# Graph network kernel, spread stage: the running offsets are added by TensorE in the sum of counts, and VectorE copies one row on

## What was changed

A new tile `run` of one row and 50 values holds the running offsets. TensorE starts the sum in `psr` with a product of a row of ones and `run`, which puts the offset into all 128 lanes and all nine groups of 50 columns. VectorE multiplies `psr` by the one-hots directly and copies the ninth group of lane 0 to `run` for the next step; at the end of the first half of the edges it copies the second half's offsets in its place. Both adjacency one-hot operations that stood between VectorE's dependent ones now stand behind the product and the copy, in one place.

```diff
--- before.py
+++ after.py
@@ -761,6 +761,7 @@
         pre = [ps(ctx, f"preS{h}", [P, 2, 2 * C], fp32) for h in range(2)]
         psr = ps(ctx, "psr", [P, 512], fp32)
         psa = [ps(ctx, f"psa{r}", [P, 512], fp32) for r in range(2)]
+        run = sb(ctx, "run", [1, HB], fp32)
         cleared, v, begun = sem(ctx, "ohpad"), sem(ctx, "v_spread"), sem(ctx, "scatter_begun")
         ea_in = [sem(ctx, f"ea_in{j}") for j in range(2)]
         ea_kept = sem(ctx, "ea_kept")
@@ -932,7 +933,7 @@
 
         @block.vector
         def _(eng):
-            steps = 2
+            steps = 1
 
             def hots(b, s):
                 j = s % 2
@@ -957,21 +958,20 @@
                 j = s % 2
                 count = Count()
 
-                def own(ins, k):
-
-                    ins.then_inc(v, count.up() and 1)
-                    between(k)
-                    eng.wait_ge(v, t * steps + count.n)
-
                 wait(eng, sent[s], b * 16 * K)
                 eng.tensor_copy(rows[s][:, :, LO:DOT], m["ends"][:, span(t * K, K), :])
                 eng.wait_ge(ranked, t + 1)
-                own(eng.tensor_tensor(
-                    ranks[:, :, :], psr[:, 0:K * HB].rearrange("p (k h) -> p k h", h=HB),
-                    m["base"][:, h, None, :].to_broadcast([P, K, HB]), ALU.add), 0)
-                eng.tensor_tensor(m["base"][:, h, :], m["base"][:, h, :],
-                                  psr[:, K * HB:(K + 1) * HB], ALU.add).then_inc(summed, 1)
-                own(eng.tensor_tensor(ranks[:, :, :], ranks[:, :, :], oh[j][:, 0:K, :], ALU.mult), 1)
+                wait(eng, idx_ready, t)
+                eng.tensor_tensor(ranks[:, :, :], psr[:, 0:K * HB].rearrange("p (k h) -> p k h", h=HB),
+                                  oh[j][:, 0:K, :], ALU.mult).then_inc(v, count.up() and 1)
+                if isinstance(b, int) and b == cut - 1 and s == NR_BUF - 1:
+                    following = m["base"][0:1, 1, :]
+                else:
+                    following = psr[0:1, K * HB:(K + 1) * HB]
+                eng.tensor_copy(run[:, :], following).then_inc(summed, 1)
+                for k in range(2):
+                    between(k)
+                eng.wait_ge(v, t * steps + count.n)
                 assert count.n == steps
                 with nc.allow_low_precision(reason="one whole number under 2**24 in each sum"):
                     eng.tensor_reduce(idx[s][:, :], ranks[:, :, :], AX.X, ALU.add).then_inc(idx_ready, 1)
@@ -1061,6 +1061,7 @@
             for j in range(2):
                 eng.memset(oh[j][:, K, :], 0.0).then_inc(cleared, 1)
             eng.memset(degm[:, :, :], 0.0).then_inc(deg_kept, 1)
+            eng.tensor_copy(run[:, :], m["base"][0:1, 0, :]).then_inc(cleared, 1)
             hots(0, 0)
             windows(0, 0)
             adj(0, 0, 0)
@@ -1156,8 +1157,10 @@
                 t = step(b, s)
                 eng.wait_ge(oh_ready, t + 1)
                 wait(eng, summed, t)
+                eng.matmul(psr[:, 0:(K + 1) * HB].rearrange("p (k h) -> p k h", h=HB), m["onesf"][0:1, :],
+                           run[:, None, :].to_broadcast([1, K + 1, HB]), start=True, stop=False, skip_group_check=True)
                 eng.matmul(psr[:, 0:(K + 1) * HB], m["tri"][:, :], oh[j][:, :, :].rearrange("p k h -> p (k h)"),
-                           start=True, stop=False, skip_group_check=True)
+                           start=False, stop=False, skip_group_check=True)
                 for d in range(1, K + 1):
                     mm = eng.matmul(psr[:, d * HB:(K + 1) * HB], m["onesb"][:, :],
                                     oh[j][:, 0:K + 1 - d, :].rearrange("p k h -> p (k h)"),
@@ -1231,7 +1234,7 @@
                 for u in range(2):
                     one(2 * i + u, u)
 
-            eng.wait_ge(cleared, 2)
+            eng.wait_ge(cleared, 3)
             turn(0, 0)
             count(0, 0)
             rounds(eng, NB // 2, two)
```

## The computation

```python
x_i, x_j = x[i], x[j]                                   # 6250 x 64 table, 206250 edges
out_i = softplus(concat([x_i, edge_attr]) @ W).reshape(-1, 4, 64)
out_j = softplus(concat([x_j, edge_attr]) @ W).reshape(-1, 4, 64)
alpha = softplus((concat([out_i, out_j]) * att).sum(-1))
...  # batch norm, segment softmax over i
aggr = segment_sum(out_j * alpha[:, :, None], i, 6250)
x = layernorm(x + aggr.mean(1) + bias)
x = layernorm(x + relu(gcn_conv(gcn_conv(x, src, dst, W1, b1), src, dst, W2, b2)))
```

## Where the time went without the edit

| | |
|---|---|
| median of 3 runs | 6497.93 us (6479.2 to 6511.68) |
| the profiled execution's own time | 6488.39 us |
| its span in the profile | 6486.7 us |
| TensorE (PE) busy | 4808.3 us, 74% |
| VectorE (DVE) busy | 4936.2 us, 76% |
| ScalarE (ACT) busy | 3977.8 us, 61% |
| GpSimd (POOL) busy | 3911.5 us, 60% |
| mean granted TensorE clock | 0.897 of full speed |

### One profiled run, no edit

The page is one execution under the profiler, slowest core; times in us unless marked ns, Lnnn a source line. Parts: engine busy times, 40 slices in busy tenths (PEclk is TensorE's granted clock), DMA queues, the critical chain, the costliest instruction groups (busy, mean ns, idle before and its releaser), DMA issues. The chain is left out here.

```text
span 6486.7 us, 158407 instructions
## 1 busy us (share of the span) xinstructions
PE 4808.3 (74%) x31074; PEld 3080.5 (47%) x31124; DVE 4936.2 (76%) x21988; ACT 3977.8 (61%) x10577; POOL 3911.5 (60%) x5381
## 2 busy tenths in 40 slices
PE   1466665767666666665999999999938888886699
PEld 0233333434333333333555555555525555554699
DVE  6577777778787777774999999999976767677333
ACT  3355554555555555554999999999967777776100
POOL 1266667667777766675666666666637777776000
PEclk8588888888888888887999999999969999998799
DMA  8755555555555555554333333333317777775698
GB/s 223 239 186 188 187 181 182 188 185 191 180 179 172 183 180 169 178 181 150 72 73 72 72 74 74 73 73 72 73 51 216 214 217 216 214 216 168 260 360 344
DMA packets 1161939, 1090.78 MB, mean 168 GB/s; under 512 B 750004, under 2 KB 1023523, under 8 KB 1142980
## 3 DMA queue, kind: packets, MB, share of 16 engines
q1 hardware_dynamic: 1033656, 684.89, 38.3%
q0 software_dynamic: 88560, 320.26, 13.2%
q10 hardware_dynamic: 39580, 84.01, 3.5%
HBM read 658.14 MB, written 430.64 MB: 168 GB/s over the span
## 5 line engine op out<-in xcount | busy, mean ns | idle before, releaser
L916 POOL DMA_INDIRECT rows<-rowS,idx x1616 | 1861.7, 1152 | 851.4 <-issue 458.8
L1203 PE MATMUL psa<-one_c,one_s 128*128 128x392 bf16 x2352 | 598.9, 368 | 730.9 <-DVE one_s L995 372.4
L2445 PE MATMUL psm<-msg,onem 128*128 128x260 f32 x3648 | 919.5, 394 | 215.7 <-issue 180.7
L1714 DVE CUSTOM_DVE_ANT_0 junk<-bufh,attb 128x64 bf16<-128x64 f32 x5472 | 1053.1, 239 | 14.4 <-ACT bufh L1762 6.3
L987 DVE TENSOR_TENSOR one_c<-ioc,pairS 128x1176 bf16<-128x1176 f16 x784 | 600.0, 765 | 493.0 <-remote 355.0
L2366 POOL TENSOR_TENSOR msg<-oj,heads 128x512 f32<-128x512 f32 x760 | 796.0, 1070 | 221.0 <-DMA oj<-rows 185.7
L2445 PEld LDWEIGHTS psm<-msg,onem 128*128 128x128 f32 x3648 | 649.7, 190 | 485.2 <-issue 409.8
L1090 ACT ACTIVATE lgS<-preS 128x1024 f32<-128x1024 f32 x404 | 412.9, 1022 | 745.2 <-remote 406.0
L1802 PE MATMUL pre<-P3h,oneT 128*128 x5472 | 756.6, 274 | 0.0
L1679 POOL TENSOR_SCALAR one<-io128b,side 128x128 bf16<-128x128 bf16 x912 | 693.1, 760 | 67.3 <-DMA side<-rows 40.9
L2378 ACT ACTIVATE dist_m<-io,sums_lanes 128x128 f32<-128x128 f32 x1368 | 499.2, 396 | 302.7 <-PE psm L2445 274.6
(11 more groups left out here) (308 smaller groups left out, 9500.0 us busy)
## 6 DMA issues: line engine op xcount, KB each, us to landing
oj<-rows SPq DMA_DIRECT2D x912, 256.0 KB
adj<-adj SPq DMA_DIRECT2D x70, 1568.0 KB, 10.0
adj<-cnts ACTq DMA_DIRECT2D x49, 1568.0 KB
side<-rows SPq DMA_DIRECT2D x912, 69.0 KB, 2.2
bufh<-rows SPq DMA_DIRECT2D x912, 64.0 KB, 2.2
eaS<-in_edge_attr_dram SPq DMA_DIRECT2D x201, 256.0 KB
low<-dlow SPq DMA_DIRECT2D x202, 252.0 KB
adj_early<-adj SPq DMA_DIRECT2D x28, 1568.0 KB, 8.3
```

The source lines that it names most:

```text
L916: eng.indirect_dma_start(out=m["rows"][h], out_offset=bass.IndirectOffsetOnAxis(ap=idx[s][:, k:k + 1], axis=0), in_=rows[s][:, k, :], in_o ...
L1203: mm = eng.matmul(psa[r][:, 0:z.GC], one_s[r][:, k, :], one_c[r][:, k, :], start=(k == 0), stop=(k == GT - 1))
L1714: ins = eng.tensor_tensor_reduce(junk[q][:, k * H + h, 0, :], buf[j][:, k, 1, h * D:(h + 1) * D], attb[:, 1, h, :], 1.0, 0.0, ALU.mult, AL ...
L2445: mm = eng.matmul(psm[j][:, 0:C + H], one[q][:, k, :], msg[q][:, k, :], start=(k == 0), stop=(k == UT - 1))
```

## Measured

New time over old: 0.9978, so close to no change.

The changed kernel takes 6468.78 us (median of 42 runs, 6436.5 to 6502.74) against 6481.6 us for the kernel before (42 runs, 6456.3 to 6511.68). The ratio is 0.9978, 95% interval 0.9968 to 0.9989: 14 us of 6480. It is a gain clear of noise, but inside half a per cent. Comparisons of one such ratio with another assume that ratios carry over between these groups.

A forecast was written before the change was run, and what follows sets the result against it. The prediction took GpSimd (about 11.9 of 13.2 us a step) and VectorE as near the limit, with VectorE often waiting for transfers. Of 121 us saved on VectorE some 45 us reach the end, TensorE's product hidden: 6455 us, range 6380 to 6515.

The forecast's parts named there:

- What VectorE saves, 0.6 us a step or 121 us: Spread stage, VectorE: 128x400 addition gone (567 ns a step), 128x50 addition becomes a copy; 0.6 us a step, 121 us.
- How much of it reaches the end, 45 us: Spread stage: GpSimd waits 14 times in 500 us for dot products; 0.6 us off each, some 45 us over the stage.
- The product on TensorE hides in its waits for one-hot lanes: Spread stage, TensorE: new fp32 product, 0.85 us a step, fits into 99.5 us of waits in 500 us, so costs nothing.
- the strongest way to a slower kernel: Added product delays sum of counts and adjacency product in steps without transfer waits: 0.2 us a step, 40 us, 6535 us.
- VectorE mostly waits for transfers: Spread stage: VectorE's wait at the next step's first column one-hot, 92 us in 500, is ended by remote and DMA transfers.
- faster by over 0.5%: Whole kernel: outcome that the changed kernel gains more than 0.5%; chance 0.5.
- within 0.5%: Whole kernel: outcome that the changed kernel's time stays within 0.5% of the kernel before; chance 0.38.

## Looking back

### Why the prediction was right in direction and too large in size

The forecast was 6455 us, 43 us or 0.66% faster, from a VectorE relief of 121 us of which 45 us were to reach the end, with TensorE's new product hidden. Measured are 6468.78 against 6481.6 us, 0.22% or 14 us faster. The main cause of the small outcome: VectorE's part of the change brings some 37 us, about a third of what it saves, and TensorE's new product, forecast to cost nothing, gives 15 to 23 us of that back. The kernel before with the product alone put in is 0.35% (plus or minus 0.18%, 23 us) slower; the changed kernel with the product done twice is 0.23% (plus or minus 0.21%, 15 us) slower than the changed kernel; the kernel before with VectorE's 128x400 addition done twice, 114 us more of VectorE, is 0.60% (plus or minus 0.19%, 39 us) slower. 37 less 23 are the 14 us measured, but only by construction, as that 37 is itself the distance between the changed kernel and the one with the product alone. The doubled addition supports it from another side. The 37 us also hold the new order, in which both adjacency one-hot operations stand behind the product and the copy; no run changed the order alone, so how they divide stays open.

The forecast time lies nearer to the measured one (14 us) than the forecast gain does (43 us against 14). That is luck: it was counted from the median of three runs, 6497.93 us, which stands 16 us above the median of 42.

- **What VectorE saves, 0.6 us a step or 121 us: right.** In the stage the three operations on ranks and offsets took 113.9 + 40.0 + 116.8 = 270.7 us before, and the product with one-hots and the copy 113.6 + 37.8 = 151.4 us after, 119 us less. Since neighbouring operations overlap, its busy time fell by 92.1 us only.

- **How much of it reaches the end, 45 us: near in size by luck, wrong in reason.** It was read from GpSimd's waits for the dot products, with GpSimd taken as nearly full at 11.9 of 13.2 us a step. Those waits fell far more, from 216.7 to 90.5 us in the stage, 126 us; but the scatters took longer, 1861.7 to 1921.5 us, and GpSimd's "remote" waits, which are waits for TensorE's product, rose from 80.0 to 140.6 us, 120 us together. An engine's wait for one releaser isn't the price of that releaser. Nor are the 11.9 us a fixed amount of work: the median of a scatter is 962 ns before and 961 ns after, and the mean moved between 1091 and 1294 ns over the kernels measured. GpSimd before, over the whole run (operation, durations, then its idle time by releaser):

```profile
L916 POOL DMA_INDIRECT rows<-rowS,idx x1616: 954/962/3352, 300.8 to 2987.9; - x180
...
  DVE rowS L1018: 216.7, 91
  remote: 80.0, 37
```

and after:

```profile
L917 POOL DMA_INDIRECT rows<-rowS,idx x1616: 954/961/4506, 302.0 to 2953.1; - x180
...
  remote: 140.6, 65
  DVE rowS L1018: 90.5, 50
```

- **The product on TensorE hides in its waits for one-hot lanes: the step that failed.** Those waits (99.5 us in 36 places in 500 us, 2.8 us each) seemed ample for 0.85 us. The product took 1.04 to 1.07 us a step, as two records (the 482 ns for 256 columns taken as its price are also one of two records), and it stands in TensorE's order ahead of the adjacency product and of the next step's products. With the product alone put in, TensorE's waits for the lanes fell from 371.8 to 275.6 us in the stage, so a good part of it was hidden, yet 23 us came out at the end. A likely reason, which no run shows by itself, is that not every step has such a wait: four adjacency products a step can wait, and the 154 waits before fall in some 115 of the 202 steps, with 1.05 us or more in some 90 of them. The mechanism named as the strongest way to a slower kernel (0.2 us a step, 40 us) was real at 0.1 us a step, 23/202; alone it would have made 6538 us, not the 6535 written. The Trainium skill, "FP8 and Floating Point Precision", section "TensorE Precision Notes", states that a true fp32 product takes four passes through the array. Here 450 columns took 1.04 to 1.07 us against 354 ns for the bf16 product of 450 columns, three times as long by the records; but the bf16 product of 50 columns already took 189 ns, so much of a record doesn't grow with the columns, and the ratio neither confirms nor contradicts the four passes.

- **VectorE mostly waits for transfers: wrong.** The releaser that the profile calls "remote", one that it couldn't name, was TensorE. In the trace before, ScalarE waits for one product of TensorE, recorded as ended at 1732.10 us, until 1736.41 us. With 252 KB of loads a step taken away, the kernel before moved by 0.13% only (0.9971 to 1.0003). With two more pairs of one-hot tiles VectorE's 355.0 us of "remote" waits at the column one-hot vanished, and 405 us of waiting stood where it takes ScalarE's output instead. So most of the saved time that was lost fell not into waits for transfers but into waits for TensorE's results: for the sum of counts they rose from 32.5 to 77.5 us, for the degree sums from 15.9 to 68.3 us, and for ScalarE's output, which itself waits for TensorE, from 60.1 to 98.0 us. The waits for the loads of the pairs rose too, from 80.3 to 97.9 us.

- **The range of 6380 to 6515 us held the time**, and "faster by over 0.5%" at 0.5 was the wrong favourite; within 0.5% had 0.38.

What stays open is why relief elsewhere made the kernel slower. With 0.49 us less of VectorE a step at the window one-hots it was 0.97% slower. With half of TensorE's fp32 products of edge attributes left out it was 0.42% slower, at a granted clock of 0.81 in place of 0.84. With four pairs of one-hot tiles it was 0.66% slower, and the change on top of them another 0.86% slower, as it is 0.35% slower on top of the lighter loads. So "a third of VectorE's saved time" is what this operation gave in this kernel, and no rate for VectorE's work in general; and the 14 us are the worth of the change in this kernel alone. None of the engines and loads relieved here gave a gain, so none was found to set the pace of these steps by itself; what orders the delays of TensorE's completions wasn't found.

### What to carry to other kernels

Price moved work twice: the engine that gives it up by doubling it there, the engine that takes it over by adding it with the result thrown away. Here that gave 39 us for 114 us on VectorE and 15 to 23 us for some 210 us on TensorE, and their difference, 16 to 24 us, is near the 14 us measured. Where four engines wait for each other within one step, don't count an idle sum as room: ask in how many steps the wait is missing. And where an instruction waits for a matmul and the profile names "remote", look in the timeline whether it is that matmul before you take it for a transfer.

### What the runs showed of the hardware

TensorE's completions are at times seen well after its records end (in the kernel before 4.3 us after a record that ended at 1732.10 us, and 4.9 us after one that ended at 1733.03 us), and what waits for them stands still in the meantime. Another such place: in the kernel before VectorE, ScalarE and TensorE did nothing from 1704 to 1705 us (columns: stretch, length, busy us of PE, PEld, DVE, ACT, POOL, granted clock, DMA share, GB/s).

```profile
1703.00:1704.00 1.00, 0.45 (x3) 0.06 (x1) 0.59 (x1) 0.00 (x0) 1.00 (x1) 1.00 0.23 83
1704.00:1705.00 1.00, 0.00 (x0) 0.00 (x0) 0.00 (x0) 0.00 (x0) 0.69 (x2) 1.00 0.00 0
1705.00:1706.00 1.00, 0.00 (x0) 0.00 (x0) 0.00 (x0) 0.56 (x1) 0.69 (x2) 1.00 0.45 166
1706.00:1707.00 1.00, 0.00 (x0) 0.00 (x0) 0.09 (x1) 0.97 (x3) 0.95 (x1) 0.51 0.68 198
1707.00:1708.00 1.00, 0.00 (x0) 0.00 (x0) 1.00 (x2) 1.00 (x2) 0.74 (x1) 0.50 0.57 200
```

The DMA share is 0.00 in one of these microseconds, so in that one at least it isn't full transfer engines that hold things up. TensorE's records stop in the microsecond from 1703 us and none follows in the rows shown; the granted clock falls from 1.00 (2.4 GHz) to 0.50 (1.2 GHz) within that pause, in the row from 1706 us. The Trainium skill, "TensorE: Matmul & The Clock Gate", section "HAM oscillation — how this bites in real kernels", tells of this pattern, short bursts of matmuls with waits between them that let the clock fall each time; this trace agrees in the place shown.

More work on TensorE went with a higher clock, less work with a lower one: the granted share in the stage is 0.84 before, 0.87 with the product alone, 0.86 after, 0.87 with the product twice, and 0.81 with half of the fp32 products of edge attributes left out. With VectorE's addition done twice, which leaves TensorE's work as it was and the stage longer, it is 0.82. The fp32 product of 256 columns went from a mean of 480 ns to 461 ns with the product alone. It saves 566.7 - 544.6 = 22 us of record time in the stage, and may be a part of why 210 us of product cost so little; no run here holds the clock fixed, so that is not shown.

GpSimd's scatters are longer on average where it waits less. With the window one-hots left out, with the addition twice, before, after, with half of the fp32 products left out, and in the changed kernel with four pairs of tiles the mean is 1091, 1126, 1152, 1189, 1249 and 1294 ns, and its waits other than "issue" are 519, 500, 393, 297, 227 and 215 us in sum. Which of the two drives the other isn't shown.
